# A two-layer graph network on one core: which tiles are fetched row by row, and how its indices are loaded

## The chip, the cores and the metric

The kernel runs on one core of a Trainium2 chip. The metric is the device time of one execution in microseconds (us), the median of several runs. The engines are TensorE (PE, with its weight loads shown as PEld), VectorE (DVE), ScalarE (ACT), GpSimd (POOL) and SyncE (SP). SP, ACT and POOL also issue DMA transfers; instructions of an engine's own sequencer are marked with a q (ACTq, SPq).

## The reference

Two layers of a graph network with 12,500 nodes and 200,000 edges, sorted by their target node, then a residual and a layer norm:

```
agg(h) = (1 + eps) * h + segment_sum(h[src], dst)        # over 200,000 edges
h   = relu(agg(x) @ W1a + b1a)      # x: 12500 x 256, W1a: 256 x 512
h   = relu(h @ W1b + b1b)           # W1b: 512 x 512
h   = relu(agg(h) @ W2a + b2a)      # W2a: 512 x 512
out = layernorm(x + (h @ W2b + b2b))   # W2b: 512 x 256
```

All is float32. The gather h[src] fetches one row of 1 KB (layer 0) or 2 KB (layer 1) for every edge.

## The kernel before

The edges are cut into 112 windows of 14 tiles of 128 edges; four windows (0 to 3) make a round, and 28 rounds a layer. In layer 0 the rows are those of x; W2a is applied there already, so that the table `hidden` of layer 1 holds the products with W2a. Layer 1 sums those, adds the bias, multiplies with W2b and normalizes.

For each tile the kernel needs the 128 source rows in SBUF, one edge per partition, and a 128 x 128 matrix of ones and zeros that says to which node of the window each edge belongs. DVE builds these matrices (`build_onehot`, line 906), and PE multiplies them with the rows, summing a window in one bank of PSUM (`sum_part`, line 618 for most tiles). Tiles 12 and 13 are split into a high and a low part first (ACT line 753 and 756, DVE line 995; PE line 631 and 604). DVE then adds the window's own rows (`window_z`, line 954).

The rows come in two ways. POOL issues one indirect DMA per tile (line 506), with indices that SP has loaded into SBUF; they go into a ring of four windows in layer 0 and of two in layer 1. The ring's slots are freed by PE's sums (waits at line 501 and 503). One tile of each round but the first and the last, tile 11 of window 3, is fetched by 128 single-row DMAs instead (`fetch_rows`, line 331): DVE turns 128 indices into addresses (line 1026), SP and ACT load these into registers (line 321) and issue one DMA per row, SP for rows 0 to 79 in four chunks of 20, ACT for rows 80 to 127 in chunks of 8, 16, 8 and 16.

A round has two halves. In the first, PE transposes the z of windows 2 and 3 of the round before (line 648), runs the layer's products on them (lines 659 and 684), and sums windows 0 and 1 of this round in between; in the second it does the same for windows 0 and 1 and sums 2 and 3. Everything is in program order on each engine. ACT's order in a half of layer 0 is: copy of the transposes (`zT`, line 764), four activations `aT` of the first product (line 773), the split of the half's first window, four activations `hT` of the second product, a chunk of 8 rows, the two copies of the third product into `staged` (line 781), the split of the second window, a chunk of 16 rows; then the next half's `zT`. In layer 1 ACT applies the activation to the transposes (line 767), splits, fetches 8 rows, normalizes (lines 786 and 790, behind DVE's statistics), splits, fetches 16 rows. PE's first product (`a_ps<-zT`) waits for `zT`, the second for `aT`, the third for `hT`.

SP's order in a round (`round_steps`): for windows 2 and 3 wait for PE's sums of the round before, load the indices of sources and targets (lines 341 and 345); a chunk of 20 rows; wait for the last z of the round before; load the own rows of four windows (line 370); store window 0's results of the round before (line 399); in layer 1 load the residual rows; 20 rows; store window 1; the indices of the next round's fetched tile; the loads for windows 0 and 1 of the next round; 20 rows; store window 2; 20 rows; store window 3. Node numbers are loaded into registers ahead of each of these steps (line 321, `base_i`).

Each engine runs the rounds between the first and the last in a loop, one round per iteration.

Of the kernel before, what the change touches and what calls it, by code (L numbers as in the profile page):

```python
# [39 lines left out]
P = 128  # L40
# [23 lines left out]
FETCH_J, FETCH_T = WINS - 1, TILES - 3  # L64
LAST_TILES = -(-(N_EDGES - (N_WIN - 1) * SPACING) // P)
ROWS_SEM = 16
SP_CHUNKS = (20, 20, 20, 20)
ACT_CHUNKS = (8, 16, 8, 16)
SP_ROWS = sum(SP_CHUNKS)
EARLY = 4  # L70
# [19 lines left out]
def build(nc, x, src, dst, src_tiles, dst_tiles, w1a, b1a, w1b, b1b, w2a, b2a, w2b, b2b, eps1, eps2, out):  # L90
    ctx = ExitStack()
    with ctx:
# [17 lines left out]
        fetched = sb("fetched", [P, F_HID])  # L110
        fetch_idx = sb("fetch_idx", [1, P], I32)
        fetch_at = sb("fetch_at", [1, P], I32)
        high = sb("high", [P, 2, SPLIT_T * F_HID], F32R)
        low = sb("low", [P, 2, SPLIT_T * F_HID], F32R)
        src_idx = sb("src_idx", [P, WINS, TILES], I32)
        dst_idx = sb("dst_idx", [P, WINS, 1 + TILES], I32)
# [76 lines left out]
        src_loaded = [sem(f"src_loaded{j}") for j in range(WINS)]  # L193
        dst_loaded = [sem(f"dst_loaded{j}") for j in range(WINS)]
# [3 lines left out]
        fetch_idx_in = sem("fetch_idx_in")  # L198
        fetch_at_ready = sem("fetch_at_ready")
        fetch_landed = [sem(f"fetch_landed{k}") for k in range(P // ROWS_SEM)]  # L200
# [90 lines left out]
        FIRST, STEADY, LAST = range(3)  # L291

        def gathered(kind, j, t):

            if kind == LAST and j == WINS - 1:
                return t < LAST_TILES
            return not (kind == STEADY and j == FETCH_J and t == FETCH_T)

        def gathers_in(layer, kind, slot, to=WINS):
            return sum(slot_of(layer, j, t) == slot and gathered(kind, j, t) for j in range(to) for t in range(TILES))  # L300

        def gathers_to(layer, r, kind, j, t):

            slot, r0 = slot_of(layer, j, t), layer * ROUNDS
            count = layer * (gathers_in(0, FIRST, slot) + (ROUNDS - 2) * gathers_in(0, STEADY, slot)
                             + gathers_in(0, LAST, slot)) + gathers_in(layer, kind, slot, j + 1)
            if kind != FIRST:
                count += gathers_in(layer, FIRST, slot) + (r - r0 - 1) * gathers_in(layer, STEADY, slot)
            return 16 * count

        def fetches_to(r, layer):
            return r - 2 * layer
# [11 lines left out]
        def fetch_rows(eng, kind, p0, n, layer):  # L324

            row = F_TAB[layer] * 4
            flat = table[layer].bitcast(U8).rearrange("n f -> (n f)")
            starts = load_regs(kind, fetch_at[0:1, p0:p0 + n], (N_NODES - 1) * row,
                               "each row's DMA checks its own address in the table")
            for p, at in enumerate(starts, start=p0):  # L330
                eng.dma_start(fetched[p:p + 1, 0:F_TAB[layer]].bitcast(U8),  # L331
                              flat[bass.ds(at, row)].rearrange("(o b) -> o b", o=1)
                              ).then_inc(fetch_landed[p // ROWS_SEM], 16)

# [3 lines left out]
        def _(sp):  # L338
            def load_src(w, j):

                sp.dma_start(src_idx[:, j, :], src_tiles[:, bass.ds(w * TILES, TILES)]).then_inc(src_loaded[j], 16)

            def load_dst(w, j):

                sp.dma_start(dst_idx[:, j, :], dst_tiles[:, bass.ds(w * TILES, 1 + TILES)]).then_inc(dst_loaded[j], 16)
# [3 lines left out]
            for j in range(EARLY):  # L349
                load_src(j, j)  # L350
# [4 lines left out]
            with nc.allow_non_contiguous_dma(reason="one node of each window"):  # L355
# [4 lines left out]
                         .rearrange("(w s) -> w s", s=SPACING)[:, 0:P]).then_inc(cuts_in, 16)  # L360
            general = load_flag(sp)
# [5 lines left out]
            def load_nodes(tile, F, tab, v, windows, layer, loaded):  # L367

                for j, node in zip(windows, node_regs(v + windows[0] - layer * N_WIN, len(windows))):
# [5 lines left out]
            def round_loads(r, layer, first_round, windows=range(WINS)):  # L375
                for j in windows:
                    if not (layer == 0 and first_round):

                        sp.wait_ge(groups_summed, groups_after((r - 1) * WINS + j))
                        sp.nop(nofuse=True)  # L380
                    if not (layer == 0 and first_round and j < EARLY):
                        load_src(r * WINS + j - layer * N_WIN, j)
                    load_dst(r * WINS + j - layer * N_WIN, j)

            def own_load(r, layer):
                with sp.If(general):
                    load_nodes(own, F_TAB[layer], base_table[layer], r * WINS, range(WINS), layer, own_loaded)
                with sp.Else():
                    load_nodes(own, F_TAB[layer], table[layer], r * WINS, range(WINS), layer, own_loaded)

            def store_windows(q, windows, layer):

                done, to = (b_read, hidden) if layer == 0 else (staged_done, out)
                for j, node in zip(windows, node_regs(q * WINS + windows[0] - layer * N_WIN, len(windows))):
# [6 lines left out]
            def load_fetch_idx(r, layer):  # L401

                at = ((r * WINS + FETCH_J - layer * N_WIN) * TILES + FETCH_T) * P
                sp.dma_start(fetch_idx[:, :], src[bass.ds(at, P)].rearrange("(a b) -> a b", a=1)).then_inc(fetch_idx_in, 16)

            for layer in range(2):
                F = F_TAB[layer]
                r0 = layer * ROUNDS
                round_loads(r0, layer, True)
                if layer:  # L410
                    store_windows(ROUNDS - 1, range(WINS), 0)
# [29 lines left out]
                own_load(r0, layer)  # L441
                if layer:
                    load_nodes(resid, F_OUT, x, r0 * WINS, (0, 1), layer, resid_loaded)

                load_fetch_idx(r0 + 1, layer)
                round_loads(r0 + 1, layer, False, (0, 1))

                def fetch_chunk(n):
                    fetch_rows(sp, mybir.EngineType.SP, sum(SP_CHUNKS[:n]), SP_CHUNKS[n], layer)

                def round_steps(r, next_fetch=False, last=False):
                    round_loads(r, layer, False, (2, 3))
                    if not last:
                        sp.wait_ge(fetch_at_ready, fetches_to(r, layer))
                        sp.nop(nofuse=True)
                        fetch_chunk(0)
                    sp.wait_ge(z_done, r * WINS)
                    sp.nop(nofuse=True)
                    own_load(r, layer)
                    store_windows(r - 1, (0,), layer)  # L460
                    if layer:
                        load_nodes(resid, F_OUT, x, (r - 1) * WINS, range(2, 2 + WINS), layer, resid_loaded)
                    if not last:
                        fetch_chunk(1)
                    store_windows(r - 1, (1,), layer)
                    if next_fetch:
                        load_fetch_idx(r + 1, layer)
                    if not last:
                        round_loads(r + 1, layer, False, (0, 1))
                        fetch_chunk(2)  # L470
# [592 lines left out]
```

## Time and profile before

| | us |
|---|---|
| runs (3) | 3924.67, 3927.16 (median), 3933.33 |
| the profiled execution | 3924.95 |
| its span in the profile | 3923.2 |
| PE busy | 3539.7 (90%) |
| POOL busy | 2930.8 (75%) |
| DVE busy | 1253.8 (32%) |
| ACT busy | 825.9 (21%) |
| mean granted PE clock | 0.986 |

Busy times count an engine's own instructions; DMA issue, register and branch instructions are not in them, so that SP has no busy time at all and ACT's leaves out its rows. PE's busy time holds matmuls that overlap one another. Layer 0 ends near 1968 us, layer 1 starts its first gather at 1971. The granted clock is told as a share of PE's full speed, 1.00 for 2.4 GHz and 0.50 for 1.2.

### The profile page before, as it was taken

Reading aid. Unit: us, or ns where it says so; the run is one execution under the profiler, and the core shown is the slowest. Engines: PE = TensorE matmul, PEld = TensorE weight load, DVE = VectorE, ACT = ScalarE, POOL = GpSimd, SP = SyncE. Lnnn points to the kernel's source line nnn. Section 1 sums busy time; section 2 is a strip of 40 time slices with the busy share of each in tenths; the row PEclk is TensorE's granted clock in tenths of the full one; section 3 lists DMA queues with packets and bytes.
Section 4 is the critical chain, followed back from the end, with each engine's and each line's share of the span. In section 5 each row is a group of like instructions: output and inputs, shape, how many; then the busy total and the mean of one; then the engine's idle time right before and its main releaser. Section 6 shows DMA issues by size and latency. Waiting matters only on the chain.

```text
span 3923.2 us, 60407 instructions
## 1 busy us (share of the span) xinstructions
PE 3539.7 (90%) x12080; PEld 2133.7 (54%) x12080; DVE 1253.8 (32%) x4742; ACT 825.9 (21%) x1676; POOL 2930.8 (75%) x3083
## 2 busy tenths in 40 slices
PE   5998999899999988999889999999999999999998
PEld 4776667666666666766634444444444444444444
DVE  3222222222222222222223334343333434334343
ACT  1221222222222221222212122122121212122121
POOL 7777777777777777777567777777777777777776
PEclk9999999999999999999999999999999999999999
DMA  5444444444444444444368787787878778787886
GB/s 154 135 129 133 129 131 128 128 132 128 134 128 131 128 126 134 128 134 127 106 206 253 237 254 238 242 248 236 253 238 252 237 239 250 237 253 238 247 242 203
DMA packets 359815, 726.19 MB, mean 185 GB/s; under 512 B 131686, under 2 KB 178698, under 8 KB 359780
## 3 DMA queue, kind: packets, MB, share of 16 engines
q0 software_dynamic: 196736, 604.57, 52.0%
q1 hardware_dynamic: 154322, 114.25, 9.5%
q10 hardware_dynamic: 8722, 7.00, 0.6%
q14 instruction: 25, 0.20, 0.0%
q8 instruction: 10, 0.16, 0.0%
HBM read 681.49 MB, written 44.04 MB: 185 GB/s over the span
## 4 chain that ended last, share of the span: by engine, by line
POOL 65%; issue 21%; PE 9%; DMA 2%; POOLq 1%; ACTq 1%; DVE 0%; ACT 0%; SPq 0%; DVEq 0%
POOL rows L506 65%; PE a_ps L659 3%; PE sum_ps L618 3%; PE b_ps L684 2%; DMA rows<-hidden,src_idx 1%; DMA rows<-in_x,src_idx 1%; POOLq L503 1%; DMA before_cut<-in_dst 0%; PE sum_ps L631 0%; POOLq L504 0%; PE t_ps L648 0%; ACTq L331 0%; ACT zT L764 0%; ACTq L733 0%; POOLq L553 0%
## 5 line engine op out<-in xcount | busy, mean ns | idle before, releaser
L618 PE MATMUL sum_ps<-rows,onehot 128*128 128x256 f32 (+1 forms) x5260 | 1910.2, 500 | 192.8 <-DMA rows<-hidden,src_idx 95.1
L506 POOL DMA_INDIRECT rows<-hidden,src_idx x1537 | 1463.7, 952 | 500.9 <-issue 497.6
L506 POOL DMA_INDIRECT rows<-in_x,src_idx x1537 | 1465.7, 954 | 470.5 <-issue 463.0
L618 PEld LDWEIGHTS sum_ps<-rows,onehot 128*128 128x128 f32 x5260 | 940.5, 190 | 1043.4 <-DMA rows<-hidden,src_idx 520.2
L906 DVE TENSOR_SCALAR onehot<-iota,dst_rel 128x128 fp32r<-128x128 f32 x3375 | 697.2, 299 | 8.0
L954 DVE SCALAR_TENSOR_TENSOR z<-own,own_scale,sum_ps 128x256 f32<-128x256 f32 (+1 forms) x224 | 137.5, 614 | 1506.6 <-PE sum_ps L631 1493.0
L659 PE MATMUL a_ps<-aT,w1b_s 128*128 128x256 f32 x1792 | 396.0, 379 | 0.6 <-ACT aT L773 0.6
L684 PE MATMUL b_ps<-w2a_s,hT 128*128 128x512 f32 x896 | 393.8, 592 | 0.6 <-ACT hT L773 0.6
L659 PEld LDWEIGHTS a_ps<-aT,w1b_s 128*128 128x128 f32 x1792 | 340.4, 190 | 47.2 <-ACT aT L773 1.0
L684 PEld LDWEIGHTS b_ps<-w2a_s,hT 128*128 128x128 f32 x896 | 170.2, 190 | 191.3 <-issue 187.5
L659 PE MATMUL a_ps<-zT,w1a_s 128*128 128x256 f32 x896 | 228.8, 413 | 38.5 <-ACT zT L764 38.5
L995 DVE TENSOR_TENSOR low<-rows,a_ps 128x512 fp32r<-128x512 f32 x222 | 149.9, 686 | 272.8 <-ACT a_ps L756 272.8
L767 ACT ACTIVATE hT<-t_ps,b2a_s 128x256 f32<-128x256 f32 x224 | 94.2, 471 | 666.4 <-PE t_ps L648 666.4
L753 ACT ACTIVATE high<-rows 128x512 fp32r<-128x512 f32 x333 | 206.5, 620 | 80.2 <-DMA rows<-hidden,src_idx 80.2
L684 PE MATMUL b_ps<-w2b_s,hT 128*128 128x256 f32 x896 | 223.3, 392 | 0.0
L659 PEld LDWEIGHTS a_ps<-zT,w1a_s 128*128 128x128 f32 x896 | 175.3, 206 | 84.1 <-ACT zT L764 53.1
L631 PE MATMUL sum_ps<-high,onehot 128*128 128x256 f32 (+1 forms) x444 | 215.8, 496 | 0.0
L648 PE MATMUL t_ps<-ident,z 128*128 128x128 f32 x672 | 122.2, 298 | 100.3 <-DVE z L954 80.9
L995 DVE TENSOR_TENSOR low<-rows,t_ps 128x512 fp32r<-128x512 f32 x111 | 75.9, 684 | 391.6 <-ACT t_ps L756 391.5
L684 PEld LDWEIGHTS b_ps<-w2b_s,hT 128*128 128x128 f32 x896 | 161.0, 189 | 54.5 <-issue 37.2
L968 DVE TENSOR_TENSOR staged<-b_ps,resid 128x256 f32<-128x256 f32 x112 | 47.5, 424 | 419.7 <-DMA resid<-in_x 366.0
L773 ACT ACTIVATE hT<-a_ps,b1b_s 128x256 f32<-128x256 f32 x224 | 106.3, 474 | 333.8 <-PE a_ps L659 333.8
(72 smaller groups left out, 1477.3 us busy)
## 6 DMA issues: line engine op xcount, KB each, us to landing
fetched<-in_x SPq DMA_DIRECT2D x2080, 1.0 KB
fetched<-hidden SPq DMA_DIRECT2D x2080, 2.0 KB
hidden<-staged SPq DMA_DIRECT2D x112, 256.0 KB, 2.3
own<-hidden SPq DMA_DIRECT2D x112, 256.0 KB
rows<-in_x,src_idx POOLq DMA_INDIRECT x1537, 2.8
rows<-hidden,src_idx POOLq DMA_INDIRECT x1537, 4.0
fetched<-in_x ACTq DMA_DIRECT2D x1248, 1.0 KB
fetched<-hidden ACTq DMA_DIRECT2D x1248, 2.0 KB
```

The source lines that it names most:

```text
L506: pool.indirect_dma_start(out=rows_at(layer, j, t, t + 1), out_offset=None, in_=table[layer][0:N_NODES, :], in_offset=bass.IndirectOffsetO ...
L618: mm = nc.tensor.matmul(into, onehot[:, j % 2, 1 + t, :].bitcast(F32), tile, start=(t == 0 and not shared), stop=(cut_short and t == LAST_ ...
L631: mm = nc.tensor.matmul(into, onehot[:, j % 2, 1 + t, :], part(tile, layer, j, t, t + 1), start=False, stop=last)
L648: mm = nc.tensor.transpose(into[:, j * P:(j + 1) * P], z[:, j0 + j, k * P:(k + 1) * P], ident[:, :])
L659: mm = nc.tensor.matmul(a_ps[:, m % 2, 0:NODES_H], w[:, k, m * P:(m + 1) * P], inT[:, k, :], start=(k == 0), stop=(k == blocks - 1))
L684: mm = nc.tensor.matmul(into, hT[:, k, j * P:(j + 1) * P], w_last[layer][:, k, :], start=(k == 0 and layer == 0), stop=(k == MB - 1))
L753: nc.scalar.activation(part(high, layer, j, t0, t1).rearrange(form, t=t1 - t0), here, ACT.Copy).then_inc(high_done, 1)
L767: nc.scalar.activation(hT[:, k, :], t_ps[:, k % 2, 0:NODES_H], ACT.Relu, bias=b2a_s[:, k:k + 1]).then_inc(t_read, 1)
L773: nc.scalar.activation(to[:, m, :], a_ps[:, m % 2, 0:NODES_H], ACT.Relu, bias=bias[:, m:m + 1]).then_inc(a_read, 1)
L906: nc.vector.tensor_scalar(onehot[:, slot, t, :], iota[:, :], dst_rel[:, slot, t:t + 1], None, ALU.is_equal).then_inc(onehot_built, 1)
L954: nc.vector.scalar_tensor_tensor(out=z[:, j, 0:F], in0=own[:, j, 0:F], scalar=own_scale[:, layer:layer + 1], in1=sum_ps[:, j % 2, 0:F], op ...
L995: nc.vector.tensor_tensor(part(low, layer, j, t0, t1).rearrange(form, t=t1 - t0), rows_at(layer, j, t0, t1).rearrange(form, t=t1 - t0), hi ...
```

## The change

The loop body of every engine now holds two rounds, called ODD and EVEN. Of their 112 tiles three are fetched row by row: tile 11 of window 2 in ODD, and of windows 1 and 3 in EVEN. There are three buffers for fetched tiles, three for their indices and addresses. SP fetches 76 rows of each tile and ACT 52. Both go through the three tiles' rows as one stream in units of four rows (`QUAD`): tile 1 and tile 2 of this pair of rounds, then tile 0 of the next pair. Register loads take at most 20 rows and begin at multiples of four; a chunk that crosses a tile or is longer than 20 rows uses two. At the start of a layer SP alone fetches the 128 rows of the first pair's tile 0. In the last pair the rows of a next pair are left out.

ACT's share is cut by half rounds, in units of four rows: (1, 2, 7), (1, 2, 7), (1, 2, 7), (1, 2, 6) in layer 0, at three places (behind the first split, behind the `hT` activations, behind the second split); in layer 1 (0, 3, 7) three times and (0, 3, 6), at the last two places. SP's share is cut into eight steps, four a round: at the round's start, behind the residual loads, behind the store of window 1 and behind that of window 2.

The indices of sources and of targets are loaded once per round, a round ahead, behind the own rows; the waits per window for them are gone on SP and POOL. The node numbers of two rounds are loaded into registers once, at the round's start. DVE computes the addresses of each fetched tile as soon as the buffer's tile has been summed, in place of once per round.

```diff
-FETCH_J, FETCH_T = WINS - 1, TILES - 3
+FETCHED = (((ODD, 2), (EVEN, 1), (EVEN, 3)), ((ODD, 2), (EVEN, 1), (EVEN, 3)))
+FETCH_T = TILES - 3
+STREAM = (((1, 0), (2, 0), (0, 1)), ((1, 0), (2, 0), (0, 1)))
-SP_CHUNKS = (20, 20, 20, 20)
-ACT_CHUNKS = (8, 16, 8, 16)
+SP_ROWS = (76, 76)
+SP_STEPS = 8
+QUAD = 4
+ACT_QUADS = (((1, 2, 7), (1, 2, 7), (1, 2, 7), (1, 2, 6)), ((0, 3, 7), (0, 3, 7), (0, 3, 7), (0, 3, 6)))
+MOST_REGS = 20
...
+        def shares(layer, p0, n, lo, hi):
+            of = [(b, later, p) for b, later in STREAM[layer] for p in range(p0, p0 + n)][lo * QUAD:hi * QUAD]
+            for b, later in STREAM[layer]:
+                ps = [p for tile, _, p in of if tile == b]
+                for k in range(0, len(ps), MOST_REGS):
+                    yield b, later, ps[k], len(ps[k:k + MOST_REGS])
...
+                def fetch_first():
+                    sp.wait_ge(fetch_at_ready, starts_to(layer, 0, 0))
+                    sp.nop(nofuse=True)
+                    for p0 in range(0, P, MOST_REGS):
+                        fetch_rows(sp, mybir.EngineType.SP, 0, p0, min(MOST_REGS, P - p0), layer)
...
+                def round_steps(rd, ends=False):
+                    r = rd.r
+                    steady = rd.kind in (ODD, EVEN)
+                    k = 0 if rd.kind == ODD else SP_STEPS // 2
+                    nodes = node_regs((r - 1 - r0) * WINS, 2 * WINS)
+                    if steady:
+                        fetch_step(k, rd.pair, ends)
                     sp.wait_ge(z_done, r * WINS)
                     sp.nop(nofuse=True)
-                    own_load(r, layer)
-                    store_windows(r - 1, (0,), layer)
+                    own_load(nodes[WINS:], layer)
+                    if rd.kind != LAST:
+                        load_src(r + 1 - r0, 1 - PARITY[rd.kind])
+                        load_dst(r + 1 - r0, 1 - PARITY[rd.kind])
...
+                    store_windows(r - 1, (0,), nodes[0:], layer)
                     if layer:
...
+                    if steady:
+                        fetch_step(k + 1, rd.pair, ends)
+                    store_windows(r - 1, (1,), nodes[1:], layer)
+                    if steady:
+                        fetch_step(k + 2, rd.pair, ends)
+                    store_windows(r - 1, (2,), nodes[2:], layer)
+                    if steady:
+                        fetch_step(k + 3, rd.pair, ends)
+                    store_windows(r - 1, (3,), nodes[3:], layer)
...
-                pool.wait_ge(src_loaded[j], 16 * r + 16)
+                if j == 0:
+                    pool.wait_ge(src_loaded[PARITY[rd.kind]], idx_loads_to(layer, rd))
...
+                def fetch_chunk(n, q, i, ends):
+                    sizes = ACT_QUADS[layer][q]
+                    lo = sum(sum(before) for before in ACT_QUADS[layer][:q]) + sum(sizes[:n])
+                    for b, later, p0, rows_n in shares(layer, SP_ROWS[layer], P - SP_ROWS[layer], lo, lo + sizes[n]):
+                        if ends and later:
+                            continue
+                        if p0 == SP_ROWS[layer]:
+                            act.wait_ge(fetch_at_ready, starts_to(layer, i + later, b))
+                            act.nop(nofuse=True)
+                        fetch_rows(act, mybir.EngineType.Activation, b, p0, rows_n, layer)
...
                     copy_transposes(h)
-                    if fetching and j0:
-                        act.wait_ge(fetch_at_ready, fetches_to(r, layer))
-                        act.nop(nofuse=True)
                     if layer == 0:
                         relu_product(h, aT, b1a_s, 0)
-                        split_high(a, r, kind)
+                        split_high(a, rd)
+                        if steady:
+                            fetch_chunk(0, q, rd.pair, ends)
                         relu_product(h, hT, b1b_s, MB)
-                        if fetching:
-                            fetch_chunk(0 if j0 else 2)
+                        if steady:
+                            fetch_chunk(1, q, rd.pair, ends)
                         copy_products(h, j0, stores_before)
-                        split_high(b, r, kind)
+                        split_high(b, rd)
...
-                    if fetching:
-                        fetch_chunk(1 if j0 else 3)
+                    if steady:
+                        fetch_chunk(2, q, rd.pair, ends)
...
+                def fetch_start(b, i):
+                    dve.wait_ge(fetch_idx_in[b], 16 * fetches_to(layer, i, b))
+                    nc.vector.tensor_scalar(fetch_at[:, b, :], fetch_idx[:, b, :], float(F * 4), None, ALU.mult
+                                            ).then_inc(fetch_at_ready, 1)
...
+                        sums(rd, j, result=result)
+                        if (rd.kind, j) in FETCHED[layer] and not ends:
+                            fetch_start(FETCHED[layer].index((rd.kind, j)), rd.pair + 1)
```

## Rows read from the trace of the kernel before

**Rows 1.** The page, chain that ended last: shares of the span by engine.

```profile
POOL 65%; issue 21%; PE 9%; DMA 2%; POOLq 1%; ACTq 1%; DVE 0%; ACT 0%; SPq 0%; DVEq 0%
```

**Rows 2.** Groups by line: operation, count | busy us, mean ns | idle us before, releasers.

```profile
L506 POOL DMA_INDIRECT rows<-in_x,src_idx x1537 | 1465.7, 954 | 470.5 <-issue 463.0 <-PE sum_ps L618 4.9 <-DMA src_idx<-in_src_tiles 2.4
L506 POOL DMA_INDIRECT rows<-hidden,src_idx x1537 | 1463.7, 952 | 500.9 <-issue 497.6 <-PE sum_ps L631 3.1 <-PE sum_ps L618 0.3
```

**Rows 3.** Timeline of POOL: start us, duration us, operation [idle before <-releaser].

```profile
4.48 1.16 POOL L506 DMA_INDIRECT rows<-in_x,src_idx  x1 [2.37 <-DMA src_idx<-in_src_tiles]
...
1908.65 0.95 POOL L506 DMA_INDIRECT rows<-in_x,src_idx  x1 [0.30 <-issue]
...
1970.99 0.94 POOL L506 DMA_INDIRECT rows<-hidden,src_idx  x1 [32.60 <-issue]
...
3880.71 0.94 POOL L506 DMA_INDIRECT rows<-hidden,src_idx  x1 [0.30 <-issue]
```

**Rows 4.** Timeline of PE, layer 0: first products of four halves.

```profile
93.44 3.72 PE L659 MATMUL a_ps<-zT,w1a_s 128*128 128x256 f32 x16 [0.69 <-ACT zT L764]
...
157.43 3.72 PE L659 MATMUL a_ps<-zT,w1a_s 128*128 128x256 f32 x16 [0.69 <-ACT zT L764]
...
188.62 3.72 PE L659 MATMUL a_ps<-zT,w1a_s 128*128 128x256 f32 x16 [0.69 <-ACT zT L764]
...
1881.19 3.72 PE L659 MATMUL a_ps<-zT,w1a_s 128*128 128x256 f32 x16 [0.69 <-ACT zT L764]
```

**Rows 5.** Timeline of ACT and its sequencer, layer 0.

```profile
247.21 5.28 ACTq L331 DMA_DIRECT2D fetched<-in_x  x16
254.88 0.60 ACT L764 ACTIVATE zT<-t_ps 128x512 f32<-128x512 f32 x1 [7.71 <-PE t_ps L648]
...
262.98 0.47 ACT L773 ACTIVATE hT<-a_ps,b1b_s 128x256 f32<-128x256 f32 x1 [2.20 <-PE a_ps L659]
```

**Rows 6.** Line 321, register loads: ns min/median/max, first and last start us.

```profile
L321 ACTq TENSOR_LOAD <-fetch_at x1: 1196/1196/1196, 245.9 to 245.9; - x1
...
L321 ACTq TENSOR_LOAD <-fetch_at x1: 719/719/719, 268.2 to 268.2; - x1
...
L321 SPq TENSOR_LOAD <-fetch_at x208: 1192/1392/1927, 92.7 to 3820.4; - x104
```

**Rows 7.** Timeline of PE, layer 0: waits and first products at four places.

```profile
154.38 0.67 PE L618 MATMUL sum_ps<-fetched,onehot 128*128 128x256 f32 x2 [1.37 <-DMA fetched<-in_x]
...
218.31 0.67 PE L618 MATMUL sum_ps<-fetched,onehot 128*128 128x256 f32 x2 [1.32 <-DMA fetched<-in_x]
...
221.38 6.68 PE L659 MATMUL a_ps<-zT,w1a_s 128*128 128x256 f32 x16 [0.69 <-ACT zT L764]
...
1777.48 5.18 PE L659 MATMUL a_ps<-zT,w1a_s 128*128 128x256 f32 x16 [0.69 <-ACT zT L764]
...
1912.72 0.70 PE L618 MATMUL sum_ps<-rows,onehot 128*128 128x256 f32 x2 [1.84 <-DMA rows<-in_x,src_idx]
...
1916.42 5.67 PE L659 MATMUL a_ps<-zT,w1a_s 128*128 128x256 f32 x16 [0.69 <-ACT zT L764]
```

**Rows 8.** Timelines of DVE and of ACT, first half of a round of layer 1.

```profile
2624.02 0.42 DVE L968 TENSOR_TENSOR staged<-b_ps,resid 128x256 f32<-128x256 f32 x1 [15.26 <-DMA resid<-in_x]
...
2630.01 4.41 ACTq L331 DMA_DIRECT2D fetched<-hidden  x14
2635.94 0.84 ACT L767 ACTIVATE hT<-t_ps,b2a_s 128x256 f32<-128x256 f32 x2 [5.37 <-PE t_ps L648]
```

**Rows 9.** Stretches: us, busy PE PEld DVE ACT POOL (count), PEclk, DMA share, GB/s.

```profile
221.00:227.00 6.00, 5.62 (x13) 4.54 (x14) 0.00 (x0) 1.37 (x4) 4.48 (x6) 0.50 0.38 107
2030.00:3860.00 1830.00, 1680.40 (x4654) 783.63 (x4653) 703.61 (x2511) 375.95 (x790) 1386.34 (x1456) 1.00 0.80 244
```

**Rows 10.** DMA queues (packets, MB, share); line 506's gathers: us from issue to landing.

```profile
q14 instruction: 25, 0.20, 0.0%
...
DMA to landing us min/median/max: 2.6/3.6/7.4
```

More of the change, by code:

```diff
@@ L295, in gathered @@
             if kind == LAST and j == WINS - 1:
                 return t < LAST_TILES
-            return not (kind == STEADY and j == FETCH_J and t == FETCH_T)
+            return not (t == FETCH_T and (kind, j) in FETCHED[layer])
         def gathers_in(layer, kind, slot, to=WINS):
[L300 to L308, printed above, removed]
-            return 16 * count
@@ L365, in node_regs, with load_nodes @@
                                  "the DMA that uses the node checks its address")
-            def load_nodes(tile, F, tab, v, windows, layer, loaded):
-                for j, node in zip(windows, node_regs(v + windows[0] - layer * N_WIN, len(windows))):
+            def load_nodes(tile, F, tab, windows, nodes, loaded):
+                for j, node in zip(windows, nodes):
                     sp.dma_start(tile[:, j % WINS, 0:F], tab[bass.ds(node, P), :]).then_inc(loaded, 16)
@@ L440, in _ @@
                     sp.nop()
-                own_load(r0, layer)
+                nodes = node_regs(0, WINS)
+                own_load(nodes, layer)
+                for b in range(len(FETCHED[layer])):
+                    load_fetch_idx(b, 0, layer)
                 if layer:
[L443 to L449, printed above, removed]
@@ L483, in _ @@
+                for rd in pair_rounds(layer, PAIRS - 1):
+                    round_steps(rd, ends=True)
+                round_steps(last_round(layer))
             sp.wait_ge(z_done, 2 * N_WIN - WINS + 1)
             sp.nop(nofuse=True)
-            load_nodes(resid, F_OUT, x, 2 * N_WIN - WINS, (2, 3), 1, resid_loaded)
-            store_windows(2 * ROUNDS - 1, range(WINS), 1)
+            nodes = node_regs(N_WIN - WINS, WINS)
+            load_nodes(resid, F_OUT, x, range(HALF, WINS), nodes[HALF:], resid_loaded)
@@ L823, in _, with round_halves @@
+                    if steady:
+                        fetch_chunk(2, q, rd.pair, ends)
+                def round_halves(rd, ends=False):
+                    half_steps(2 * rd.r - 1, 2, rd, rd.r - 1, ends)
+                    half_steps(2 * rd.r, 0, rd, rd.r, ends)
+                first, last = first_round(layer), last_round(layer)
                 for j in range(HALF):
-                    split_high(j, first, FIRST)
+                    split_high(j, first)
                 if layer == 0:
@@ L834, in _ @@
+                with act.Fori(0, PAIRS - 1) as i:
+                    for rd in pair_rounds(layer, i):
+                        round_halves(rd)
+                for rd in pair_rounds(layer, PAIRS - 1):
+                    round_halves(rd, ends=True)
+                round_halves(last)
+                h = 2 * last.r + 1
                 copy_transposes(h)
@@ new lines, in _ @@
+                first, last = first_round(layer), last_round(layer)
+                for b in range(len(FETCHED[layer])):
+                    fetch_start(b, 0)
+                for j in range(WINS):
+                    sums(first, j, reused=(layer == 1),
+                         result=(2 * first.r, 0, first.r, resid_batches(first.r)) if j == HALF else None)
+                with dve.Fori(0, PAIRS - 1) as i:
+                    for rd in pair_rounds(layer, i):
+                        round_sums(rd, ends=False)
```

329 lines of the change are left out of this document (177 added, 152 removed).

## The prediction

> **What bounds the kernel now.** I read the chain that ended last first: GpSimd (POOL) with its gathers and the "issue" gaps between them makes up nearly the whole of it [rows 1]. The groups by line say what one gather costs: 0.95 us busy, then 0.30 us in which it waits for nothing; real waits sum to a few us of 3900 [rows 2]. The timeline of POOL gives the pace. In layer 0 the first gather starts at 4.48 us and the last one of the last round's window 1 at 1908.65; 23 of the 1537 gathers follow it, so 1513 intervals make 1904.2 us, 1.2585 us each. In layer 1 the gather of 3880.71 has 17 behind it, so 1519 intervals from 1970.99 give 1.2572 [rows 2, 3]. A steady round is 55 gathers, 69.2 us.
>
> Then the second in line, which decides this case. In layer 0 PE with its partner ACT runs a half round (transposes, three products, two windows summed) in 31.19 us whenever rows are there: 157.43 to 188.62 [rows 4]. POOL needs 34.6 (27.5 gathers). PE starts behind POOL: the product of 93.44 follows the first round's last gather, due at 4.48 + 55 x 1.2585 = 73.7, by 19.7 us, where at POOL's heel it follows by some 8 (1908.65 to 1916.42 [rows 3, 7]). PE closes these 12 us at 3.4 us a half.
>
> **The change, part by part.** POOL loses one gather per pair of rounds, 13 a layer: 13 x 1.2585 = 16.4 us in layer 0 and 13 x 1.2572 = 16.3 in layer 1, if POOL still sets the pace. Its half becomes 27.25 gathers, 34.3 us; a pair 137.2. Fewer waits on indices and half the loop-backs give nothing: they lie beside a gather, the 0.30 us gap is the same everywhere.
>
> SP: 80 rows a round become 114, at 0.33 us some 11 us more, while it drops seven small loads and most loads of node numbers. SP now has rounds with idle stretches of over 10 us, so this is hidden; without that cover the own load would slip by up to 11 us a round. In layer 1 the order helps: the rows of the first step stand ahead of the wait for z, so own and resid go out some 8 us sooner (20 rows of 0.33 and their load of 1.4 [rows 5, 6]). DVE now waits 15 us for resid [rows 8], but PE sums the next window meanwhile, so I book nothing (0 to 1 us a round). DVE's three multiplications per pair instead of two (0.2 us each) lie in its idle time; behind their wait for indices stands the next window's split, but the indices are loaded nearly a round ahead. The first tile's 128 rows on SP at each layer's start (about 51 us) end before the first own load is used: 0, up to 2 us. The first index load is four times as large: 0, up to 1 us on the first gather.
>
> ACT: 24 rows a half become 39 on average, and the place matters. The 4 rows behind the first split fit: 0.48 us load plus 1.3 lie in a gap of 2.20 us before hT, ACT's part of them beside PE's sums [rows 5]. The 8 rows behind the second products are the old ones. The last chunk grows from 16 rows to 28 (24 in the fourth half), and the next thing in ACT's order is the copy zT, on which PE's first product waits. Now: register load from 245.9 for 1.20, 16 rows from 247.21 to 252.49, zT at 254.88, so 2.4 us are free in a half at PE's own pace [rows 5, 6]. After: 28 rows need two loads (20 and 8 registers). Loads of 16 and 8 took 1.196 and 0.719, so 0.06 a register: 1.43 and 0.72 (SP's 20 took 1.19 to 1.93) [rows 6]. Rows at 5.28/16 = 0.33 make 9.24. With the gaps 11.5 instead of 6.5: 5.0 more against 2.4 free, **zT comes 2.6 us late**. With 24 rows (20 and 4) it is 1.0 late. Bounds: 2.2 to 3.1, from SP's spread of load times.
>
> At full clock this alone would be harmless: a pair takes 4 x 31.19 + 3 x 2.6 + 1.0 = 133.6 us, below POOL's 137.2. But PE then stands still in one piece, 0.69 + 2.6 = 3.3 us, right after 0.57 for z and 0.66 of transposes. What the trace shows of such places: idle 1.84, 0.57 and 0.69 up to the product of 1916.42, which then took 5.67 us instead of 3.72 [rows 7]; idle 1.32 (the fetched tile) and the same two up to 221.38, 6.68 us, with a granted clock of 0.50, that is 1.2 instead of 2.4 GHz [rows 7, 9]. The sparing case is 154.38, idle 1.37 before 157.43, 3.72 [rows 4, 7]. So with some 2.6 us of standing still, cut in pieces, it went either way; the new place stands still for 3.9, nearly all in one piece, more than any of these. I let the clock fall in every half after 28 rows, and in half of those after 24 (2.3 us). Price: nine first products of layer 0 ran slow, 5.18 to 6.68, mean 5.99 (the first, the lowest and the last of the nine stand in [rows 7]), so 2.27 us; all of it is on the path, as zT, product, aT, second product, hT, third product, staged, last chunk follow one another. The bounds are 1.46 and 2.96.
>
> The Trainium skill, page "TensorE: Matmul & The Clock Gate", section "HAM oscillation — how this bites in real kernels", says of a kernel that waits between bursts that it is throttled anew each time, "Every single K-tile". By that rule each late half pays; by today's frequency, nine halves of 55, the sum would be the first rival's. The trace here has no gap of this size inside a layer, so the rule stands against rows of smaller gaps.
>
> **The sum.** From the product of 93.44 (first half of the first steady round) to that of the last round, now 1881.19 [rows 4], there are 52 halves. After: 52 x 31.19 = 1621.9; lateness 12 x (3 x 2.6 + 1.0) + 2 x 2.6 = 110.8 (in the last pair the next pair's rows fall away, so two halves are not late); clock (12 x 3 + 2) + 6 = 44 times 2.27 = 99.9. The product comes at 93.4 + 1621.9 + 110.8 + 99.9 = 1926.0, 44.8 later than now. The next half, now 35.2 us (1881.19 to 1916.42), runs free at 31.2: -4.0. Layer 0 ends 40.8 us later. Layer 1 starts with PE on POOL's heel; there ACT has room: the last chunk of its tight half now ends at 2634.42, 1.5 us before hT, but its start hangs on normalize, thus on resid, which comes 8 us sooner [rows 8]. So layer 1 gives its 16.3. If resid doesn't come sooner, hT is 3.5 us late once a round, still under the 5.7 us a round that PE idles (1680 us busy of 1830 [rows 9]). Net +24.5 on the profiled execution's 3924.95 (span 3923.2 and 1.75 around it; the median of the runs is 3927.16, 2 higher): **3949.4, say 3950**.
>
> **The rivals.**
> First, POOL keeps the pace in both layers: -16.4 - 16.3 = -32.7, **3892**. For it: ACT's pair of 133.6 is below 137.2, so 3.6 us a pair of clock cost are free. It decides at 93.4 + 1621.9 + 110.8 = 1826.1 against POOL's 1881.19 - 16.4 = 1864.8: below 38.7 us of clock cost in all, 0.9 for each of 44 falls, POOL wins. With one fall in six halves (20 us) it does. Against it: gaps of over 3 us, and PE's 12 us behind at the start, so that no wait for rows spreads the idle time.
>
> Second, an instruction fetch at ACT's loop-back on top of the forecast. A round on ACT now has at least 48 x 2 instructions for rows (a move and a DMA each) and some 30 activations; the pair has about 390. The instruction queue's rows show 25 packets in the whole run, so today's loops fetch nothing at their loop-back [rows 10]. If the longer one does, it costs a DMA's landing, 2.6 to 7.4 us by the gathers [rows 10], in front of zT: 12 loop-backs in layer 0, 31 to 89 us, **3981 to 4038**; in layer 1 it is covered. The Trainium skill, "Runtime: NRT & Kernel Launch", section "Instruction fetch mechanics", says that most engines hold two blocks of 256 instructions and that a taken branch out of them stalls for a fetch. By that rule 390 instructions may or may not lie in two blocks; the trace's short loops agree with it and cannot show more.
>
> Third, the rows come too late for PE's fetched tiles, a wait in place of the gather: against it, each tile's rows are complete half a round or more before use. It would cost 1 to 2 us a tile where PE sets the pace, 3950 plus 50; I give it nearly nothing.
>
> **How the numbers follow.** Forecast 0.58, first rival 0.34, second and third together 0.08. The forecast's own range, from lateness (0.3 us in 38 halves, 11), the clock's price (0.4 of 44, 18, its bounds 36 and 30) and the number of falls (6, 14), is 3920 to 3980. The measurement tells about 0.2% (8 us) from no change. Of the forecast's 0.58 some 0.43 lies above 3935, 0.11 within 0.2% and 0.04 below. So faster 0.38, same 0.11, slower 0.51. The range of 8 in 10 takes in the first rival: 3889 to 3985.
>
> **What would show it.** In layer 0: ACT's last chunk of 28 rows ending after PE's transposes, zT directly behind it, PE idle for about 3.3 us before the first product, products of 5 to 7 us in most halves, a granted clock below today's, halves of 35 to 37 us, POOL waiting for PE's sums late in the layer. In layer 1: gathers 1.257 us apart, resid sooner, clock 1.00. Wrong would be: POOL's gap of 0.30 throughout layer 0 and PE waiting for rows at each half's end as now.

## The result, and the profile after

The changed kernel takes 4025.45 us in the median (4023.6 to 4026.55) against 3929.65 of the kernel before: a ratio of 1.0244, with a 95% interval of 1.0226 to 1.0262. It is slower, as forecast, but 75 us more so than the 3950 forecast, and above the range of 3889 to 3985.

The page of the profiled execution shows which engine gained and which lost (busy us and share, the instruction queue's packets and MB, the chain's shares):

```profile
span 4023.6 us, 65478 instructions
...
PE 3547.4 (88%) x12080; PEld 2230.4 (55%) x12080; DVE 1249.4 (31%) x4752; ACT 822.8 (20%) x1676; POOL 2902.9 (72%) x3057
...
q14 instruction: 327, 2.68, 0.2%
...
PE 40%; POOL 28%; issue 13%; ACTq 12%; DMA 3%; ACT 2%; DVE 1%; POOLq 1%; SPq 0%; DVEq 0%
```

Where [rows 1] had POOL at 65% of the chain, PE now has 40%, and ACT's sequencer (ACTq), which issues the row DMAs, has 12% where it had 1%. The instruction queue moves 327 packets instead of 25 [rows 10].

The groups by line say what the chain's new members wait for (busy us, mean ns of one; then idle us before them and who ended it):

```profile
L567 POOL DMA_INDIRECT rows<-in_x,src_idx x1524 | 1450.7, 952 | 561.7 <-issue 436.7 <-PE sum_ps L694 98.8 <-PE sum_ps L681 13.2
L567 POOL DMA_INDIRECT rows<-hidden,src_idx x1524 | 1450.7, 952 | 535.5 <-issue 526.9 <-PE sum_ps L694 5.2 <-PE sum_ps L681 3.4
...
L722 PE MATMUL a_ps<-zT,w1a_s 128*128 128x256 f32 x896 | 320.6, 534 | 212.0 <-ACT zT L828 212.0
...
L828 ACT ACTIVATE zT<-t_ps 128x512 f32<-128x512 f32 x56 | 33.4, 597 | 608.9 <-issue 559.1 <-PE t_ps L711 49.7
...
L1046 DVE TENSOR_TENSOR staged<-b_ps,resid 128x256 f32<-128x256 f32 x112 | 47.4, 424 | 220.9 <-DMA resid<-in_x 166.6 <-PE b_ps L747 49.5 <-DVE meanvar L1051 4.4
```

POOL's gathers are 13 fewer in each layer and cost the same 0.952 us, but in layer 0 they now wait 112 us for PE's sums (4.9 us before, [rows 2]). The third line is the case in one row: PE waits 212.0 us in front of the first products (it was 38.5, which is 56 times 0.69), and a record of them takes 534 ns instead of 413. The fourth says whose fault the wait is: zT itself waits for "issue", that is for ACT's own sequence, and no longer for PE's transposes. The same two groups in the kernel before:

```profile
L659 PE MATMUL a_ps<-zT,w1a_s 128*128 128x256 f32 x896 | 228.8, 413 | 38.5 <-ACT zT L764 38.5
L764 ACT ACTIVATE zT<-t_ps 128x512 f32<-128x512 f32 x56 | 33.4, 597 | 585.0 <-PE t_ps L648 585.0
```

Two halves of layer 0 on the timeline of ACT and PE, first one behind ACT's loop-back, then an ordinary one:

```profile
819.05 8.69 ACTq L367 DMA_DIRECT2D fetched<-in_x  x24
...
825.80 0.66 PE L711 MATMUL t_ps<-ident,z 128*128 128x128 f32 x4 [0.57 <-DVE z L1032]
...
831.63 0.60 ACT L828 ACTIVATE zT<-t_ps 128x512 f32<-128x512 f32 x1 [12.86 <-issue]
832.28 6.74 PE L722 MATMUL a_ps<-zT,w1a_s 128*128 128x256 f32 x16 [5.83 <-ACT zT L828]
...
858.67 10.32 ACTq L367 DMA_DIRECT2D fetched<-in_x  x28
...
865.16 0.66 PE L711 MATMUL t_ps<-ident,z 128*128 128x128 f32 x4 [0.57 <-DVE z L1032]
869.11 0.60 ACT L828 ACTIVATE zT<-t_ps 128x512 f32<-128x512 f32 x1 [10.97 <-issue]
869.76 6.78 PE L722 MATMUL a_ps<-zT,w1a_s 128*128 128x256 f32 x16 [3.95 <-ACT zT L828]
```

In the second half the 28 rows end at 868.99, 3.2 us after the transposes (865.82); zT follows at once, and PE, idle for 3.95 us, runs its product in 6.78 instead of 3.72. In the first half the 24 rows end at 827.74, and zT comes only 3.9 us later. What lies between is in the view of line 905, ACT's loop, for 820 to 835 us:

```profile
L905 ACTq COMPARE_BRANCH  x1: 50/50/50, 827.8 to 827.8; - x1
L905 ACTq FUSED_REGOPS  x1: 59/59/59, 831.5 to 831.5; - x1
```

The branch takes 0.05 us, and the next instruction of the loop starts 3.64 us later. The loop of layer 0 is run 12 times and so branches back 11 times; the gap is 3.0 to 3.9 us at each of the 11, and in the kernel before it was 0.2. In the trace one 8 KB packet of the instruction queue falls into each of these 11 gaps, and into each of the 33 others like them on ACT and SyncE: the engine stands still while its next instructions are fetched.

**The account of layer 0.** From the product at 94.12 to that at 2001.77 (1881.19 in [rows 4]) there are 52 halves, 1907.7 us. 52 x 31.19 is 1621.9; what the gaps exceed 0.69 by adds up to 173.3, and what the products exceed 3.72 by to 112.3 (50 slow products, mean 5.96). 0.2 us is left over.

**Layer 1.** POOL's first and last gather:

```profile
2085.62 0.94 POOL L567 DMA_INDIRECT rows<-hidden,src_idx  x1 [71.10 <-issue]
...
3999.78 0.95 POOL L567 DMA_INDIRECT rows<-hidden,src_idx  x1 [0.30 <-issue]
```

It starts 114.6 us later than in [rows 3] and lasts 1914.2 us between these two, where the kernel before took 1931.0 (1970.99 to 3902.03): 16.9 us gained. The end behind the last gather is 2.6 us longer. 114.6 - 16.9 + 2.6 = 100.3; the two spans differ by 100.4.

### The profile page after: what moved, and what is told of

Same layout as the page of the kernel before. It is cut to its first block, busy times and chain, and to the rows that moved or that the text cites. A ratio compares the mean times of both kernels' runs of the same rounds, so it can differ in the third digit from the quotient of the medians.

```text
span 4023.6 us, 65478 instructions
## 1 busy us (share of the span) xinstructions
PE 3547.4 (88%) x12080; PEld 2230.4 (55%) x12080; DVE 1249.4 (31%) x4752; ACT 822.8 (20%) x1676; POOL 2902.9 (72%) x3057
## 4 chain that ended last, share of the span: by engine, by line
PE 40%; POOL 28%; issue 13%; ACTq 12%; DMA 3%; ACT 2%; DVE 1%; POOLq 1%; SPq 0%; DVEq 0%
POOL rows L567 28%; PE a_ps L722 18%; PE b_ps L747 11%; PE sum_ps L681 9%; ACTq L367 9%; DMA rows<-hidden,src_idx 3%; ACTq L357 2%; ACT zT L828 1%; PE sum_ps L694 1%; ACT t_ps L820 1%; PE sum_ps L666 1%; PE b_ps L745 0%; PE t_ps L711 0%; DMA before_cut<-in_dst 0%; DVE z L1032 0%
## 5 line engine op out<-in xcount | busy, mean ns | idle before, releaser
L681 PE MATMUL sum_ps<-rows,onehot 128*128 128x256 f32 (+1 forms) x5208 | 1814.5, 492 | 119.7 <-DMA rows<-hidden,src_idx 111.5
L567 POOL DMA_INDIRECT rows<-in_x,src_idx x1524 | 1450.7, 952 | 561.7 <-issue 436.7
L681 PEld LDWEIGHTS sum_ps<-rows,onehot 128*128 128x128 f32 x5208 | 959.3, 190 | 853.7 <-issue 405.9
L722 PE MATMUL a_ps<-zT,w1a_s 128*128 128x256 f32 x896 | 320.6, 534 | 212.0 <-ACT zT L828 212.0
L722 PEld LDWEIGHTS a_ps<-zT,w1a_s 128*128 128x128 f32 x896 | 243.6, 281 | 279.7 <-ACT zT L828 225.3
L747 PE MATMUL b_ps<-w2b_s,hT 128*128 128x256 f32 x896 | 234.0, 406 | 0.0
L828 ACT ACTIVATE zT<-t_ps 128x512 f32<-128x512 f32 x56 | 33.4, 597 | 608.9 <-issue 559.1
```

The costliest lines, as they stand in the source:

```text
L567: pool.indirect_dma_start(out=rows_at(layer, j, t, t + 1), out_offset=None, in_=table[layer][0:N_NODES, :], in_offset=bass.IndirectOffsetO ...
L681: mm = nc.tensor.matmul(into, onehot[:, j % 2, 1 + t, :].bitcast(F32), tile, start=(t == 0 and not shared), stop=(cut_short and t == LAST_ ...
L722: mm = nc.tensor.matmul(a_ps[:, m % 2, 0:NODES_H], w[:, k, m * P:(m + 1) * P], inT[:, k, :], start=(k == 0), stop=(k == blocks - 1))
L747: mm = nc.tensor.matmul(into, hT[:, k, j * P:(j + 1) * P], w_last[layer][:, k, :], start=(k == 0 and layer == 0), stop=(k == MB - 1))
```

## The experiments

Theory: layer 0 loses by three things that add up, zT late by ACT's long last chunk, the fetch at ACT's loop-back, and the clock that falls when PE has stood still. Rivals: slow products for another reason; the pair loops or the three tiles as such.

**Filling PE's gap.** Matmuls without a use are put between transposes and first product.

```diff
+ if rd.kind in (ODD, EVEN):
+     keep_busy(20 if rd.kind == ODD and j0 else 12)
  first_product(h)
...
+ def keep_busy(n):
+     for _ in range(n):
+         nc.tensor.matmul(a_ps[:, 0, 0:NODES_H], w1a_s[:, 0, 0:P], w1a_s[:, 0, 0:NODES_H], start=True, stop=True)
```

> The changed kernel with added work on TensorE: in layer 0, between each steady half's transposes and its first product, 12 matmuls of 128x256 whose result is never read (20 in the first half of a pair, where the gap is longer). They do not bring zT any earlier; they only fill the 3.6 to 6.2 us in which TensorE stands still. Theory A (two costs: the lateness of zT, 173 us up to the last round, and the fall of the clock behind the standing still, 50 falls of 2.25 = 112 us): first products back at 3.72 us, the second cost goes, the time is 4025 - 112 = 3913, at most a few us more where the 12 matmuls outlast the gap; the remaining 173 us of lateness hardly shows, because the halves are then 34.2 us, and POOL's own pace is 34.3. Rival B (the first products are slow for another reason, for instance because the late rows and zT collide with them): products stay near 6 us and the time stays at 4025 or rises.

Measured: 4007.22 us, ratio 1.0206 (1.0189 to 1.0223). All products were fast, but 12 matmuls are 24 records and lasted 5.35 us, and 20 lasted 8.9, longer than the gaps, so that three halves of a pair took 35.42 us and the one ahead of the long filler 38.88: I had read the 3.72 us of a product as 16 matmuls, and it is 8. The filler had become the delay. With 6 matmuls instead of 12, and 9 instead of 20:

> As the run before with added matmuls, but half as many: 6 ahead of the first product (9 in the first half of a pair). A matmul of 128x256 here is two records of 0.223 us, so 12 of them lasted 5.35 us and 20 lasted 8.9, longer than the gap that they were to fill; 6 last 2.7 and 9 last 4.0 and end before zT comes. Theory A (the clock falls because TensorE stands still): first products at 3.6 to 3.7 us, halves of 34.2 us and 36.0 in the first of a pair, last round's first product at 93.4 + 1621.9 + 173.3 = 1888.6 instead of 2001.8, time 4025 - 112 = 3913. Rival B (a lead of 1.0 to 1.4 us that still stands empty is enough for the fall): products near 5.5, time 3980 to 4020. Rival C (products were slow for another reason): 4025.

Measured: 3916.01 us, against 3921.69 of the kernel before beside it, ratio 0.9984 (0.9974 to 0.9993). The group of its first products:

```profile
L722 PE MATMUL a_ps<-zT,w1a_s 128*128 128x256 f32 x896 | 209.7, 387 | 65.5 <-ACT zT L835 65.5
```

And one half on PE's timeline:

```profile
859.11 2.76 PE L728 MATMUL a_ps<-w1a_s 128*128 128x256 f32 x12
862.98 3.72 PE L722 MATMUL a_ps<-zT,w1a_s 128*128 128x256 f32 x16 [1.11 <-ACT zT L835]
```

zT is as late as in the changed kernel; only the standing still is gone, and with it the slow products (387 ns a record instead of 534; one of 52 was slow). The granted clock of layer 0 (the column PEclk, third from the right), first in the changed kernel, then with the filler:

```profile
100.00:1860.00 1760.00, 1534.79 (x6107) 1180.06 (x6106) 424.10 (x1762) 361.08 (x713) 1266.13 (x1332) 0.92 0.43 125
100.00:1860.00 1760.00, 1668.57 (x7179) 1296.86 (x7179) 454.41 (x1871) 385.78 (x762) 1332.90 (x1401) 1.00 0.45 132
```

During the slow product of 832.28 it was 0.54 in the changed kernel, during the one of 862.98 here 1.00. The product of the last round comes at 1895.96 instead of 2001.77, 105.8 us sooner, and the time goes from 95.8 us above the kernel before to 5.7 below. So the clock's share of 112 us is shown, less a few us where the filler outlasts the gap (3.3 already at the first product, 97.40), and rivals B and C fall. It also shows that 3 us of lateness alone cost little, since halves of 34.2 us are at POOL's own pace of 34.3. The half ahead of a loop-back still takes some 36.1, a pair then 138.7 against POOL's 137.2, and PE's start behind POOL is not made up: the last round's product stays 31 us behind POOL's pace (1864.8, below).

**No loop-back on ACT.** Layer 0's loop over pairs written out, for ACT alone.

```diff
- with act.Fori(0, PAIRS - 1) as i:
+ for i in range(PAIRS - 1):          # layer 0 only
      for rd in pair_rounds(layer, i):
          round_halves(rd)
```

> The changed kernel, ACT's loop over pairs of rounds in layer 0 written out, so that it has no branch there; everything else, the last chunks of 28 and 24 rows too, as it is. Theory A (an instruction fetch behind each taken loop-back branch, 3.4 us, stands in front of zT once a pair): the gaps of the first half of each pair fall from 5.2 to 6.2 us to about 1.7 to 2.5 (0.69 and the lateness of a 24-row chunk), 11 or 12 times 3.4 = 37 to 41 us, and up to half of those 12 clock falls (13 us) with them: 3970 to 3988. Rival B (it is not the branch but what stands behind it, a semaphore or the move from one pair to the next): no change, 4025. Rival C (code that runs straight on has to be fetched as well and stalls the engine every so often): 4025 or more, with stalls of some us on ACT in other places.

Measured: 3985.91 us, ratio 1.015 (1.0133 to 1.0167): 58.6 us above the kernel before beside it, instead of 95.8. The first half of a pair on the timeline of ACT and PE:

```profile
805.73 9.09 ACTq L367 DMA_DIRECT2D fetched<-in_x  x24
814.87 0.60 ACT L828 ACTIVATE zT<-t_ps 128x512 f32<-128x512 f32 x1 [9.27 <-issue]
815.52 5.41 PE L722 MATMUL a_ps<-zT,w1a_s 128*128 128x256 f32 x16 [2.29 <-ACT zT L828]
```

zT now follows the 24 rows at once, and the gap is 2.29 us where it was 5.83. The group of the first products, 212.0 and 534 in the changed kernel:

```profile
L722 PE MATMUL a_ps<-zT,w1a_s 128*128 128x256 f32 x896 | 315.3, 528 | 175.5 <-ACT zT L828 175.5
```

The gaps behind the 11 loop-backs are 39.5 us shorter, 3.6 each; the other gaps are 3.0 us longer, and the 50 slow products 5.3 us shorter in all. So the product of the last round comes 40.7 us sooner (1961.10 against 2001.77). Of the clock's cost hardly anything came back, none of the falls: all 50 late halves still have a slow product, after gaps of 2.0 us too. The instruction queue still moves 296 packets, so straight code is fetched as well, but without a stall in front of zT (rival C).

**Other divisions of the rows.** The same change, with ACT's chunks in layer 0 as follows (in units of four rows, for the three places in a half). The last two give ACT the same 36 rows in every half; the 12 rows that the expectation of the run with 20 names are a slip. In the first, the fourth half's last chunk has 12 rows.

```diff
- SP_ROWS = (76, 76)
- ACT_QUADS = (((1, 2, 7), (1, 2, 7), (1, 2, 7), (1, 2, 6)), ...
# last chunk of 16 rows
+ SP_ROWS = (88, 76)
+ ACT_QUADS = (((1, 3, 4), (1, 3, 4), (1, 3, 4), (1, 2, 3)), ...
# last chunk of 20
+ SP_ROWS = (80, 76)
+ ACT_QUADS = (((1, 3, 5), (1, 3, 5), (1, 3, 5), (1, 3, 5)), ...
# last chunk of 24
+ SP_ROWS = (80, 76)
+ ACT_QUADS = (((1, 2, 6), (1, 2, 6), (1, 2, 6), (1, 2, 6)), ...
```

> The changed kernel with the rows of layer 0 divided otherwise: SyncE issues 88 of each tile's 128 rows instead of 76, ACT 40 instead of 52, and ACT's last chunks have 16 rows (12 in the half before the loop-back) instead of 28 (24). Layer 1 as it is. Theory A (all of the loss in layer 0 comes from the length of ACT's last chunk): zT is on time as before the change, TensorE stands still for 0.69 us, the clock holds, POOL keeps its pace, and the whole gain of 13 gathers a layer appears: 3892 to 3898, some 30 us under the kernel before. Rival B (the loss lies in the pair loops or in three tiles as such): 3950 to 4025. Rival C (SyncE becomes late: 132 rows a round at 0.33 us and their loads are some 55 us of its 69 us, and own loads, stores and index loads stand behind them): 3900 to 3950 with waits on own, staged or src_idx.

> The changed kernel, layer 0's rows divided 80 to SyncE and 48 to ACT, ACT's 12 rows a half in chunks of 4, 12 and 20 (all halves alike). Theory A (slack of 2.4 us ahead of zT against the last chunk; a loop-back's fetch of 3.4 us added in the first half of a pair): 20 rows take 1.32 + 0.24 = 1.56 us more than 16 did, so zT is on time by 0.8 us in three halves (gap 0.69, product 3.72), and 2.6 us late behind the loop-back, with a slow product there: a pair of at most 4 x 31.19 + 2.6 + 2.3 = 129.7 us, under POOL's 137.2: 3892 to 3898. Rival B (any longer chunk than 16 makes zT late): 3930 or more.

> As the run with chunks of 4, 12 and 20, the same 12 x 4 = 48 rows on ACT and 80 on SyncE, but four rows of every half moved from the middle chunk to the last one: 4, 8 and 24. Theory A (it is the place of the rows, not their number): zT 1.5 us late in each half, 4.9 behind the loop-back (gaps 2.0 to 2.3 and 5 to 6 us), products of 5.2 to 5.5: a pair of 3 x (31.19 + 1.5 + 1.6) + 31.19 + 4.9 + 1.8 = 140.8 us against POOL's 137.2, the last round's first product at about 93 + 13 x 140.8 - 8 = 1915 against 1865 at POOL's pace: 3940 to 3950, some 50 us slower than the other division. Rival B (the clock holds at gaps of 2 us in at least half of the cases): a pair of 137 us, 3894 to 3905.

Measured, with the start of the last round's first product beside it (changed kernel: 2001.77):

| last chunk | us | ratio to before (95%) | product at |
|---|---|---|---|
| 16 rows | 3893.85 | 0.9920 (0.9903 to 0.9936) | 1865.74 |
| 20 rows | 3890.54 | 0.9920 (0.9903 to 0.9936) | 1868.32 |
| 24 rows | 3950.54 | 1.0069 (1.0053 to 1.0086) | 1932.84 |

The group of the first products, 16 rows, then 20 and 24, each of its own run:

```profile
L722 PE MATMUL a_ps<-zT,w1a_s 128*128 128x256 f32 x896 | 225.1, 408 | 38.5 <-ACT zT L828 38.5
```

```profile
L722 PE MATMUL a_ps<-zT,w1a_s 128*128 128x256 f32 x896 | 230.2, 415 | 43.9 <-ACT zT L828 43.9
```

```profile
L722 PE MATMUL a_ps<-zT,w1a_s 128*128 128x256 f32 x896 | 304.0, 513 | 159.1 <-ACT zT L828 159.1
```

With 16 rows the idle time is again 56 x 0.69, and the gain of the removed gathers is there in full; the product of the last round stands within 1 us of where POOL's pace puts it (1881.19 less 13 gathers, 1864.8). With 20 rows only a loop-back that finds PE ahead of POOL is late:

```profile
188.50 3.72 PE L722 MATMUL a_ps<-zT,w1a_s 128*128 128x256 f32 x16 [0.76 <-ACT zT L828]
222.70 6.48 PE L722 MATMUL a_ps<-zT,w1a_s 128*128 128x256 f32 x16 [2.92 <-ACT zT L828]
256.65 3.72 PE L722 MATMUL a_ps<-zT,w1a_s 128*128 128x256 f32 x16 [0.69 <-ACT zT L828]
```

At 188.50 the 20 rows just fit; at 222.70 the fetch is added to them. The last two runs differ in one thing, whether four rows of a half stand in the middle chunk or in the last: 60 us. That the pair loops or three tiles as such make the loss, rival B of the first of them, falls: with 16 rows ACT's branch is still followed by 2.4 to 3.1 us, and that costs nothing, as zT is not late for it (no gap above 0.75 us). SyncE with 88 rows of each tile brought the own rows last in front of DVE's z five times, up to 383 us (rival C); in the total that does not show.

**The long chunk in the kernel before.**

```diff
- SP_CHUNKS = (20, 20, 20, 20)    ACT_CHUNKS = (8, 16, 8, 16)
+ SP_CHUNKS = (16, 16, 12, 12)    ACT_CHUNKS = (8, 28, 8, 28)    # 28 loaded as 20 and 8
```

> The kernel before, with one thing of the change: ACT's last chunk of each half has 28 rows (loads of 20 and 8) instead of 16, SyncE 56 rows a round instead of 80, in both layers. The loops over single rounds, the two tiles a pair and the index loads stay. Theory A (the length of that chunk is enough): in layer 0 the halves become 31.19 + 3.0 + 2.25 = 36.4 us instead of 34.6, the last round's first product comes at 93.4 + 52 x 36.4 = 1986 instead of 1881, the time is about 3927 + 100 = 4027, layer 1 as before. Rival B (lateness without a fall of the clock: 31.19 + 3.0 = 34.2 is still under POOL's 34.6): 3927 to 3930. Rival C (it takes the loops over pairs too): between the two, with gaps below 3 us.

Measured: 4174.19 us, ratio 1.063 (1.0613 to 1.0648), a loss of 247 us where the theory had 100. Two halves on the timeline of PE and ACT:

```profile
1930.45 6.50 PE L659 MATMUL a_ps<-zT,w1a_s 128*128 128x256 f32 x16 [3.66 <-ACT zT L764]
...
1956.33 10.29 ACTq L331 DMA_DIRECT2D fetched<-in_x  x28
...
1967.76 1.19 PE L618 MATMUL sum_ps<-fetched,onehot 128*128 128x256 f32 x2 [6.15 <-DMA fetched<-in_x]
```

The halves that end with a gap of 3.66 take 36.4 us, as expected. The others, which begin with the product behind that gap, take 42: with one buffer a tile is used in the round that fetches it, its last row leaves ACT at 1966.62, and PE waits 6.15 us for it. I had left this place out of the sum. So the run shows lateness and clock without pair loops, but its total is that of another wait.

**The loop's length alone.** ACT's loops of the kernel before over two rounds instead of one.

```diff
- with act.Fori(first + 1, last) as r:
-     half_steps(2 * r - 1, 2, r, STEADY, r - 1)
-     half_steps(2 * r, 0, r, STEADY, r)
+ with act.Fori(0, (ROUNDS - 2) // 2) as i:
+     for r in (2 * i + first + 1, 2 * i + first + 2):
+         half_steps(2 * r - 1, 2, r, STEADY, r - 1)
+         half_steps(2 * r, 0, r, STEADY, r)
```

> The kernel before, only ACT's loops in both layers taken over two rounds instead of one: the same rows, chunks and order, half as many loop-backs, a loop body of about 330 instructions instead of 165. Theory A (the stall comes with the length of the loop body alone): ACT's branch is followed by some 3 us without an instruction (0.2 before), the instruction queue moves more than 25 packets, zT comes about 1 us late in the first half of a pair where TensorE runs at its own pace; POOL's pace hides it: 3925 to 3930. Rival B (330 instructions still stay in the engine's store, and the stall needs the 430 of the changed loop): 0.2 us behind the branch and about 25 packets. Rival C (the stall comes from the waits and loads that the change added behind the branch): as B.

Measured: 3922.99 us, ratio 1.0001 (0.9991 to 1.0012). The page's row of the instruction queue:

```profile
q14 instruction: 88, 0.72, 0.1%
```

And the view of line 828, ACT's loop, for 205 to 224 us:

```profile
L828 ACTq COMPARE_BRANCH  x1: 54/54/54, 219.3 to 219.3; - x1
L828 ACTq FUSED_REGOPS  x1: 59/59/59, 222.5 to 222.5; - x1
```

In layer 0, where the body has 345 instructions in the trace, 2.4 to 3.2 us pass behind the branch each time; in layer 1, with 323, 0.2 us. So A holds for layer 0, B for layer 1, and C falls: nothing of the change is in this kernel but the longer body. POOL's pace hides the stall, as expected; zT does not come late even once (no gap above 0.75 us).

## Why the prediction went right and wrong

**The bound.** Right: POOL bound before, PE with ACT binds layer 0 after, and POOL keeps layer 1. PE's own half of 31.19 us carried the account to 0.2 us.

**zT's lateness after the long chunk.** Right in kind, undersized: 3.05 us in the mean instead of 2.6. In the half shown the two register loads took 1.70 and 0.83 us (booked 1.43 and 0.72), and the first row behind each load 0.46 instead of 0.23. After 24 rows it was 1.5 us (mean gap of 2.16 in the run without loop-back) instead of 1.0. Together some 23 us.

**The loop-back.** This step failed. It stood among the rivals, with a chance of 0.08 together with another, and the sum held nothing for it; it came on top of the forecast, 11 times 3.6 us (not 12 times), 39.5 us, and is the largest part of the miss. With the loop written out the time is 3985.91, just past the upper end of the range. The price was inside the bounds given (2.6 to 7.4 us). That this rival's time of 3981 to 4038 holds the result is in part luck: by the measured price it would be 3990, and the other 36 us came from lateness and clock. The row that I rested on, 25 packets [rows 10], said only that bodies of up to 262 instructions (SyncE's, in layer 1) fetch nothing; ACT's became 477. Every body of 345 instructions or more on ACT or SyncE had the stall, and none up to 323, DVE's 307 among them, had it. The Trainium skill, "Runtime: NRT & Kernel Launch", section "Instruction fetch mechanics", had the rule: two blocks of 256 instructions for most engines, and a taken branch out of them waits for a fetch. The runs agree in kind, but not by the count alone: bodies of 345 and 477, fewer than the 512 of two blocks, stalled. Whether they lay across three blocks no run shows.

**The clock.** Right in kind, the number of falls too low: 50 times 2.25 us (112.3) instead of 44 times 2.27 (99.9). I let half of the halves after 24 rows keep the clock; all of them lost it, in the changed kernel (there with the fetch before them) and in the run without it.

Lateness with the loop-back 173.3 instead of 110.8, clock 112.3 instead of 99.9, and a start 0.7 us later: 75.6 of the 75.8 us between 1926.0 and 2001.77.

**Layer 1 and what was booked at nothing.** POOL gave 16.9 us (booked 16.3), and the end is 2.6 us longer, where I had nothing; in the seven runs with this layer 1 it lasts 20.5 to 25.2 us behind the last gather, so that this is no more than their spread. resid came sooner: DVE's wait for it fell from 366.0 to 166.6 us in all. SyncE's rows were hidden, even though its pair loop stalls at each loop-back too (2.9 to 3.4 us with 585 instructions in layer 0, 2.7 to 4.0 with 606 in layer 1). No fetched tile came late.

**The first rival**, POOL at its pace in both layers, is what the same change does with last chunks of 16 or 20 rows: 3893.85 and 3890.54, for 3892.

## What to carry to other kernels

A DMA issued by an engine that also computes is priced by what stands next in that engine's order: the same 36 rows a half cost nothing or 60 us, by where four of them stood. Before a loop is made longer, count its instructions on each engine and look at what follows the branch; if that is on the path, the loop's end belongs to an engine, or a place, with slack. When PE waits in one piece, add to the wait what its next matmuls lose by the clock; here this was two thirds as much again (112.3 to 173.3 us).

## What the runs showed of the hardware

- In the changed kernel, in the run without loop-back and in that with 24 rows, all 50 late halves between the first and the last round ran their first product slowly, 150 of 150, at 5.1 to 6.8 us instead of 3.72; PE had waited 1.9 to 6.6 us in front of them. In the kernel before, with waits in smaller pieces, it was nine of the 56 products of layer 0 [rows 7]. With matmuls without a use in the same place it was one of 52, and the mean granted clock of the core went from 0.955 to 0.993.
- The stall behind a branch is 2.4 to 4.25 us, on ACT and SyncE alike, and appeared between bodies of 323 and of 345 instructions. Where a body begins was not varied, so the two numbers are no bound for another kernel. PE's loop over a pair, 1095 records in layer 0 and 767 in layer 1, showed 0.06 us behind its branch, once 0.10. The Trainium skill, "Runtime: NRT & Kernel Launch", section "Instruction fetch mechanics", gives PE a store four times as large as that of most engines, and the 0.06 us agree with it.
- A load of registers took 0.83 us for 8 and 1.70 for 20 in the half shown, 0.07 us for each further register. The Trainium skill, on the page and in the section just named, speaks of some 200 ns a register; here the measurement decides.
